# Blank rows written behind batch 6, batch 5's router further forward in the last batch, and each load of xt ahead of the stores of split queries and keys

**Trace summary.** The page is one execution under the profiler, slowest core; times in us unless marked ns, Lnnn a source line. Parts: engine busy times, 40 slices in busy tenths (PEclk is TensorE's granted clock), DMA queues, the critical chain, the costliest instruction groups (busy, mean ns, idle before and its releaser), DMA issues.

```text
span 549.9 us, 12959 instructions
## 1 busy us (share of the span) xinstructions
PE 463.3 (84%) x3218; PEld 385.7 (70%) x3219; DVE 367.0 (67%) x1711; ACT 320.9 (58%) x1087; POOL 226.6 (41%) x244
## 2 busy tenths in 40 slices
PE   4368878768878777879896999999999999999993
PEld 3245657556756555754356899999999999998772
DVE  4025586929696989787734677777777777771574
ACT  1049898848888898954103556555565555653024
POOL 0000000070435353737771557666666666665000
PEclk9757999979898999899998999999999999999998
DMA  4579749976959682439966855555555555521994
GB/s 133 120 232 253 176 113 259 238 225 202 237 138 237 179 202 71 142 95 401 413 233 188 307 160 166 151 156 167 147 166 151 165 165 165 153 73 66 421 414 171
DMA packets 68715, 107.92 MB, mean 196 GB/s; under 512 B 9269, under 2 KB 55098, under 8 KB 67520
## 3 DMA queue, kind: packets, MB, share of 16 engines
q1 hardware_dynamic: 53472, 74.62, 47.6%
q0 software_dynamic: 10752, 26.13, 14.3%
q10 hardware_dynamic: 4448, 6.65, 3.6%
HBM read 64.03 MB, written 43.33 MB: 195 GB/s over the span
## 4 chain that ended last, share of the span: by engine, by line
PE 45%; DMA 20%; DVE 10%; SPq 8%; POOL 6%; issue 6%; ACT 4%; POOLq 0%; ACTq 0%; DVEq 0%
PE bank L726 20%; PE bank L735 10%; POOL routed L1437 6%; DMA k_scratch<-k_lo 6%; DMA expert_w<-expert_out 6%; PE bank L716 5%; DVE s_neg L1015 4%; DMA k_pack<-k_scratch 4%; SPq L431 3%; ACT probs L831 2%; PE bank L500 2%; DMA xt<-xT 2%; SPq L382 2%; DMA xg_all<-routed 2%; PE bank L563 1%
## 5 line engine op out<-in xcount | busy, mean ns | idle before, releaser
L1437 POOL DMA_INDIRECT routed<-rows,position x96 | 93.5, 974 | 192.4 <-DVE position L1179 164.0
L1447 POOL DMA_INDIRECT expert_out<-rows,out_row x128 | 130.5, 1020 | 84.1 <-issue 61.2
L831 ACT ACTIVATE probs<-s_neg,m_neg 128x128 f32<-128x128 f32 (+1 forms) x256 | 113.9, 448 | 41.6 <-DVE m_neg L1015 41.4
L1015 DVE CUSTOM_DVE_ANT_0 s_neg<-bank,bias_sb 128x128 f32<-128x128 f32 (+1 forms) x256 | 79.8, 351 | 56.5 <-PE bank L532 55.3
L929 ACT ACTIVATE eg<-bank 128x128 f32<-128x128 f32 x128 | 35.5, 277 | 84.5 <-PE bank L726 82.5
L735 PE MATMUL bank<-expert_w,ea 128*128 x256 | 78.6, 389 | 2.2 <-issue 1.0
L532 PE MATMUL bank<-k_pack,q_pack 128*128 128x256 f32 (+1 forms) x128 | 59.3, 472 | 15.8 <-DMA k_pack<-k_scratch 13.2
L726 PEld LDWEIGHTS bank<-x1T,xn 128*128 128x128 f32 x512 | 67.9, 194 | 3.5 <-issue 0.3
L726 PE MATMUL bank<-x1T,xn 128*128 128x128 f32 x512 | 68.5, 277 | 0.0
L936 ACT ACTIVATE rows<-bank,pick 128x256 f32<-128x256 f32 x128 | 60.0, 468 | 2.6 <-DVE out_row L1346 2.2
L546 PE MATMUL bank<-cst,probs 128*128 128x128 f32 x256 | 44.2, 300 | 13.8 <-ACT probs L831 12.9
(11 more groups left out here) (162 smaller groups left out, 798.8 us busy)
## 6 DMA issues: line engine op xcount, KB each, us to landing
xg_all<-routed SPq DMA_DIRECT2D x128, 137.5 KB, 2.2
expert_w<-expert_out SPq DMA_DIRECT2D x16, 768.0 KB, 13.1
expert_w<-expert_weights SPq DMA_DIRECT2D x9, 1024.0 KB, 23.8
q_pack<-q_scratch SPq DMA_DIRECT2D x32, 256.0 KB, 4.7
routed<-empty SPq DMA_DIRECT2D x8, 550.0 KB, 13.5
k_pack<-k_scratch SPq DMA_DIRECT2D x16, 256.0 KB, 7.0
expert_w<-expert_weights ACTq DMA_DIRECT2D x8, 384.0 KB, 4.9
xt<-xT SPq DMA_DIRECT2D x9, 256.0 KB, 7.1
```

What stands on the lines that cost most here:

```text
L831: act.activation(probs[g % 2][qb][:, 2 * pair + r, :], s_neg[u][:, r, 0:n], ACT.Exp, bias=m_neg[:, u, r:r + 1], scale=-1.0, accum_out=row_ ...
L1015: dve.tensor_tensor_reduce(out=s_neg[u][:, r, 0:n], in0=SCORES[u][:, n * r:n * r + n], in1=bias_sb[:, REP * g + 2 * pair + r, SEQ - n:SEQ] ...
L1437: pool.indirect_dma_start(routed, bass.IndirectOffsetOnAxis(ap=position[b % ROW_BUFS][:, t, j:j + 1], axis=0), rows[b % ROW_BUFS][:, t, :] ...
L1447: pool.indirect_dma_start(expert_out, bass.IndirectOffsetOnAxis(ap=out_row[:, k:k + 1], axis=0), ey[k], None, bounds_check=TOKENS * TOPK - ...
```

**Starting point.**

- median of 3 runs: 552.78 us (549.53 to 555.93)
- the profiled execution: 551.69 us, its span 549.9 us
- PE busy: 463.3 us (84%)
- DVE busy: 367.0 us (67%)
- ACT busy: 320.9 us (58%)
- POOL busy: 226.6 us (41%)
- moved by DMA: 107.92 MB, mean 196 GB/s
- mean granted clock of TensorE: 0.949 of full speed

**Reference program.**

```python
x = L0_attn_x                                    # (8, 256, 256)
x = _layernorm(x + attention(x, Wq, Wk, Wv, Wo)) # 16 heads of 16, 4 key/value groups, causal,
                                                 # a bias of -slope * sqrt(distance)
x = _layernorm(x + experts(x))
# experts: 32 of them (256 -> 128 -> 256, silu(g) * u), the router is
scores = sigmoid(xf @ gate_w.T)                  # (2048, 32)
# the 4 best of 8 groups of 4 experts, by each group's maximum, then the 6 best experts in these
w = w / sum(w) * 2.5
# y = sum over the 6 experts of w * expert(x), plus a shared expert of inner width 256
```

**Patch.** Three edits. In SyncE's body the load of xt of batch b + 3 stands ahead of `store_qk(b + 2)`, where it stood between it and `pack(b + 2)`. The eight blank-row writes are issued in body 6 where they were issued in body 1, behind the same call (`keep_x1`). In body 7 alone (where `ahead` is false) VectorE's router pieces of batch 5 follow a table of their own, `LAST_AT_UNIT`, and TensorE's `ranks(5)` is in unit (2, 1), where it was in (3, 0). The computation and the number of instructions stay as they are.

```diff
             def body(b, par, h, one_behind, two_behind, ahead, two_ahead):
+                if b + 3 < BATCH + 1:
+                    load_xt(b + 3, 1 - par)
                 if two_ahead:
                     store_qk(b + 2, par, h + 1)
-                if not isinstance(b, int) or b + 3 < BATCH + 1:
-                    load_xt(b + 3, 1 - par)
...
-                if isinstance(b, int) and b == 1:
+                if b == BATCH - 2:
                     for i in range(BATCH):
                         write_pads(i)
...
-                        if g == 3 and u == 0 and two_behind:
+                        if (g, u) == ((3, 0) if ahead else (2, 1)) and two_behind:
                             ranks(b - 2, par)
...
             AT_UNIT = {(0, 1): (0,), (0, 2): (1,), (0, 3): (2,), (1, 1): (3,), (1, 2): (4, 5),
                        (1, 3): (6,), (2, 0): (7, 8), (2, 2): (9,), (3, 1): (10,), (3, 2): (11,)}
 
+            LAST_AT_UNIT = {(0, 1): (0,), (0, 2): (1,), (0, 3): (2, 3), (1, 1): (4, 5), (1, 2): (6,),
+                            (1, 3): (7, 8), (2, 0): (9,), (2, 2): (10,), (2, 3): (11,)}
+
...
-                            for piece in AT_UNIT.get((g, u), ()):
+                            for piece in (AT_UNIT if ahead else LAST_AT_UNIT).get((g, u), ()):
```

**After the run.** The edit saved 1.1% of the run time.

The changed kernel takes 542.28 us (median of 13 runs, 539.34 to 546.11), the kernel before 548.14 us (13 runs beside them, 545.63 to 555.93). The ratio is 0.9887 with a 95% interval of 0.9858 to 0.9917: **6.2 us less, between 4.6 and 7.8**. The forecast was 8.4 us less and 544.4 us. The median of before was 552.78 over the three runs shown ahead of the prediction and is 548.14 over 13, so the forecast time started 4.6 us too high and its gain was 2.2 us too large; the two offset each other, and that 544.4 lies only 2.1 us from what was measured is in part luck.

The account below looks back on a forecast made before the run. Bounds: SyncE's stores, packs, blank-row writes and xt load early in the loop, GpSimd's 36 scatters in the middle. Terms -7.0 + 0 + 0 - 1.4 = -8.4 us gave 543.3 from the profiled run, 544.4 us as median; range 539.5 to 550.0.

Parts of the forecast that it names:

- Blank rows out of body 1: SyncE's list, body 2 to 3: eight issues (14.77 us) leave; TensorE's 4.3 us wait and what follows go, -7.0 us.
- that hole: TensorE around body 3's query projection: 7.0 us over neighbouring bodies, 4.3 of wait and about 2.7 of slow clock and refilling.
- Its bounds of 4.3 and 8.5: Body 2 to 3 gain: 4.3 if the slow clock returns for another reason, 8.5 if slow stretches lengthen the neighbours.
- rival A: Body 3: only the wait goes, no clock gain and little at the tail; -4.3 - 0.5, 548.0 us; chance 0.18.
- Slow clock with the hole: TensorE in body 3: clock at 0.50 belongs to the idle time and goes with it, about 2.7 us including refilling.
- Load ahead of the stores: SyncE, loads of xt in bodies 0 to 5: in time either way without blank rows; cost 0, bounds -0.3 to +1.
- Rival D: SyncE's round lengthened by the load ahead of the stores, 0.4 us a body over some four: 546.4 us; chance 0.05.
- Blank rows in body 6: Kept rows and weights issued 20.7 and 24.6 us behind the writes shift later but stay covered: cost 0, upper bound 1.5.
- rivals B and C: Kept rows and weights late behind blank rows, slots released late: B 545.9 us, chance 0.12; C 556.9 us, chance 0.03.
- Router forward: Body 7: batch 5's position and scatters, and so the slots, 1.4 us earlier; bounds 0 and 2.4.
- the bound of 1: TensorE in unit (2, 1): ranks may hold up the scores about 1 us; cost 0, upper bound 1.

Follow-up runs that it names:

- blank_rows_by_pool: Changed kernel with GpSimd issuing all blank-row writes, four in body 0 and four in body 1, SyncE none: 549.07 us, ratio 1.0025.
- codes_ahead: Changed kernel with GpSimd's copy of the next batch's codes moved between the 6th and 7th scatter of a batch: 538.11 us, ratio 0.9796.
- router_alone: Kernel before with only batch 5's router order in body 7 changed, load and blank rows in their old places: 544.84 us, ratio 0.9949.
- changed_again: Changed kernel profiled and timed again, nothing altered: 541.78 us against 548.64 for the kernel before, ratio 0.9887.

**Why the prediction was right, and where its sum was off.**

The measures over all traces, with the kernels grouped by what they have at the place:

| | old | new |
|---|---|---|
| early stretch, load behind or ahead of the stores | 48.44, 48.65, 50.08, 51.01, 51.18, 50.00, 48.80; mean 49.7 | 46.44, 48.09, 47.19, 49.08, 46.71; mean 47.5 |
| wait for xt in body 1 in the same traces | 0, 0.19, 1.55, 0.93, 2.30, 1.51, 1.34 | 0 in all five |
| step, writes in body 1 or 6, load behind the stores on the old side | 33.69, 33.07, 27.67, 26.64; mean 30.3 | 26.25 to 26.38 in eight |
| tail, router's old or new table | 51.86, 52.04, 52.12, 52.00, 52.10, 52.04; mean 52.0 | 50.53, 50.44, 50.60, 50.92, 50.63; mean 50.6 |

(The `blank_rows_by_pool` pair is left out of the first two rows, since its writes fall there; the doubled writes are left out of the row that they lengthen; `codes_ahead` and its pair, which have another order on GpSimd, out of the last.)

**Blank rows out of body 1, forecast -7.0.** The mechanism held: the writes hold SyncE's list, the wait goes with them (though a part of the lateness, some 5 us, was the load's slower landing, 10.4 us behind the writes and 5.8 without, which the prediction did not set apart), the step falls to 26.3 us, and no other wait came in its place. With the writes doubled the step is 56.66 us. The size was off: the mean over four traces of the old order is 30.3 - 26.3 = -4.0 us, with -0.3 and -7.4 at its ends, and the timing of this edit alone says -1.3 (-3.2 to +0.7). The step of the prediction that failed is "the size of that hole is best read between equal places of successive bodies": this is a good way to read one execution, but it was one, and the hole is large in two of four traces. Its bounds of 4.3 and 8.5 came from the same trace and so missed the small holes altogether. In such executions rival A's result, little more than the tail, is what happens, though not by A's mechanism: the wait itself is small there.

**Slow clock with the hole.** The step's 2.7 us beyond the wait were forecast to go with it. In body 3 this is borne out at both ends: waits of 4.29, 3.36 and 27.84 us are followed by a projection of 3.78 us at clock 0.50, waits of 0.19, 1.22 and 1.92 us by one of 1.99 us. That fits the rule that the prediction weighed (the Trainium skill, TensorE: Matmul & The Clock Gate, Part 1), activity lifting the clock. In body 1, though, 0.93 us was followed by 3.78 us and 1.34 us by 1.99: a wait's length alone doesn't decide it. Where it was 0.93 us (`router_alone`), the clock was at 0.50 from 58.6 us on, before the wait began at 59.4.

**Load ahead of the stores, forecast 0.** Too small: it is worth 2.2 us in the early stretch by the means of the traces, and 1.0 (alone) or 2.5 us (in the whole) by the timings. The one profile happened to show no wait in body 1, so this edit seemed to have nothing to remove but the hole that the blank rows' removal already took. Rival D, a longer round of SyncE, does not appear: after the change the stores follow the load by 0.5 to 5.7 us and TensorE's one wait for packs, at the start of the loop, is there in both profiles.

**Blank rows in body 6, forecast 0.** Right at the end: the tail with the new table is 50.44 to 50.92 us with the writes in body 6 and 50.60 and 50.63 without. The cover is smaller than the prediction had it, though. In `changed_again` the last write lands at 238.3, 5 us behind the weights' first issue (233.33), where 0 to 4 were forecast, and the last weights land 4 us ahead of the first slot, not 11. The shared expert's slack is 2.9 us. The lateness of rivals B and C is real, and one set of writes does not reach it; but in the doubled run it comes to the end through the rows' load behind the weights, which neither named, and not through the shared expert.

**Router forward, forecast -1.4.** Right: 52.0 - 50.6 = -1.4 us in the tail, the first scatter at 232.57 against a forecast of 233.6, the slots at 283.55 against 284.7 (the run is 1.9 us early from its first logits on and loses 1.1 of that between the logits of batches 2 and 6). TensorE waits 0.85 us for `seen`, within the bound of 1. This wait lies ahead of batch 6's logits, so the tail could not show it; but the step from the logits of batch 5 to those of 6 is 21.03 to 21.75 us in the eight traces with the new table and 21.31 to 23.50 in the six with the old, so no cost of it shows there either. The timing of this edit alone, -2.8 (-0.7 to -5.0), includes the term.

**The sum.** From the traces -4.0 - 2.2 - 1.4 = -7.6 us, against -6.2 (-4.6 to -7.8) timed. The forecast of -8.4 took the blank rows' term 3.0 too high and the load's 2.2 too low; two errors from one cause, a single profile, partly cancelled, and that the total came near is in so far luck. A third place stood in no sum: from the logits of batch 2 to those of 6 the four traces with SyncE's old order take 97.9 to 99.3 us, mean 98.9, and nine with either change to it 98.1 to 102.3, mean 100.1 (the doubled writes in body 1, 102.6, left out). If that is not scatter, 1.2 us of the gain are given back there, and -6.4 is left; what would cause it was not tested. The single edits' timings (-1.0, -1.3, -2.8) sum to -5.1; their intervals are some 3 to 4 us wide, so how the 6.2 us split between the first two edits stays uncertain by about 2 us.

**What to carry to other kernels.**

Read a wait that decides a forecast in more than one execution of the same kernel where a second can be had: a transfer that is about as late as its consumer is early gives 0 in one trace and 4 us in the next, and a profile with the largest hole overstates the edit as one with none hides another. A bulk write with a late deadline belongs behind everything that has an early one, but its new place has a limit that a doubled copy finds in one run. Giving it to an idle engine does not take it out of the way of loads that run beside it.

**What the runs showed of the hardware.**

Issuing is not a fixed price. Eight writes of 550 KB took SyncE 12.4 to 14.8 us to issue in body 1 and 15.8 to 16.6 in body 6 (1.5 to 2.1 us each, over ten traces), sixteen took 39 us in body 1 and 44 us in body 6, with single issues of up to 7.86 us. In body 1 the first eight of the sixteen were issued within 14 us, as eight alone are, and the last eight took 25. It would fit that the issuer is held once enough writes are on their way, but no run tests that. GpSimd issued four of the same writes in 3.24 us, and in 2.98 the second time.

TensorE also ran slow where it had not waited for xt at all: in `codes_ahead` the projection of body 1 took 3.23 us with no wait for xt ahead (in the 2.80 us before it TensorE was busy for 1.52), in `changed_again` that of body 2 2.96 us (busy for 2.54 of the 3.30 us before), and the changed kernel had, late in the loop (stretch, us, busy by engine, clock, DMA share, GB/s):

```profile
186.00:188.00 2.00, 1.40 (x11) 1.08 (x10) 1.97 (x13) 2.00 (x9) 1.67 (x2) 1.00 1.15 222
188.00:190.00 2.00, 1.66 (x7) 1.37 (x8) 1.58 (x9) 2.00 (x11) 1.39 (x3) 0.59 1.10 302
190.00:192.00 2.00, 2.00 (x12) 2.00 (x11) 0.26 (x3) 2.00 (x8) 1.70 (x2) 0.50 1.05 349
```

The clock fell behind 2 us in which TensorE had been busy for 1.40, and then TensorE had work throughout at the half level. Such stretches lie in other bodies in each trace, and are part of why the four steps behind batch 2's logits sum to anything from 97.9 to 102.6 us, and differ between two traces of one kernel (100.24 and 98.06 in the changed one). In these three TensorE had been idle for part of the time just ahead; what decides when the clock falls was not found.
